# Scores of a token with itself as VectorE products, and a triangular substitution's last columns moved, in a two-layer transformer kernel

## The chip, the cores and the metric

The kernel runs on one core of one Trainium2 chip, in float32. The metric is the device time of one execution in microseconds (us). Five engines work side by side and meet only at semaphores: TensorE (PE, matmuls into the eight PSUM banks), VectorE (DVE), ScalarE (ACT), GpSimd (POOL) and SyncE (SP, which issues most of the DMAs). Each engine executes its own instructions strictly in the order in which they are written, so an instruction that waits for a semaphore holds up all that stand behind it on its engine.

## What is computed

Two transformer layers over 4 batches of 1024 tokens, 256 channels. Layer 0 is a gated delta rule (attention with a recurrent state) and a mixture of 16 routed and 2 shared experts. Layer 1 is a complex linear recurrence and a mixture of 8 experts. The change lies in two places: the delta rule's chunks, where a triangular system has to be solved by substitution, and the linear recurrence, which is

```python
q, k, v, a = (c[..., 0], c[..., 1], c[..., 2], c[..., 3])   # complex, 8 heads x 32
mag2 = a.real * a.real + a.imag * a.imag
a = a * (jax.lax.rsqrt(mag2) * jax.nn.sigmoid(jnp.log(mag2)))
kv = jnp.einsum('blhd,blhe->blhde', k, v)
...
_, h = jax.lax.associative_scan(comb, (a_e, kv), axis=1)     # h_t = a_t h_(t-1) + kv_t
y = jnp.einsum('blhd,blhde->blhe', q, h)
```

The output of token t is a sum over the tokens s up to t of a score (q_t times the product of the decays a between s and t, times k_s) with the values v_s. The term s = t has no decay in it: its score is the plain product q_t k_t, summed over the 32 channels of a head.

## The kernel before

The 1024 tokens are worked in 8 segments of 128 tokens, all 4 batches at once (512 columns). A turn of the program does layers 0 and 1 for one segment (part `rest`), the delta rule of the next (`nxt`) and the projections of the one after that (`pre`). A turn takes some 351 us; the last segment's turn has neither `nxt` nor `pre`, and two turns ahead of the first fill the pipeline. After the turns, the second mixture runs as 39 tiles of 256 tokens (the last 740 us), which the change doesn't touch. Order on each engine is the order in which the code is written; between engines semaphores set it (`signal`, `at`, `up`).

In one turn, the stretch that the change touches goes like this.

- **Substitution** (`substitute`, L1177 on DVE; L1746 on POOL). For column t = 1..31 and each of two halves c, POOL multiplies the t x t triangle solved so far with row t, and DVE sums the products into column t. POOL's products of column t wait for DVE's sums of column t-1 of the same half, so the two engines alternate. The table `SUB_STEPS` says which columns stand behind which tile of layer 0's mixture on DVE: 24 and 25 ahead of `down_residual(0)`, 26 and 27 behind it, 28 to 31 behind all residuals. Then `sub_ok` releases a copy through device memory (needed at the end of the turn), and POOL's memsets of four buffers.
- **Residuals** (`down_residual`, L1359 to L1367; `down_norm`). PE makes the mixture's down product batch by batch (L2084); DVE adds each batch to the residual stream and normalises batches 0 to 2 and then 3; PE transposes them (L2094), ACT scales (L804), PE applies `w_in` (L1850, 8 records).
- **Planes.** PE makes 12 planes (24 matmuls in 48 records of L1850): for each half of the heads (hg = 0, 1) the real and imaginary parts of a, q and k. ACT copies each out (L824). DVE turns a into the decay in `for hg in range(HG)`, L1452 to L1459 ("magnitude part" below, one for each hg, with ACT's square root in between).
- **Scores of a token with itself** (`level(hg, 0)`). PE multiplies K and Q of each head and 32-token block, 32x32 by 32x64 (L2158, 128 matmuls for each hg), and DVE keeps the diagonals by a predicated copy (L1409). Ahead of that copy DVE multiplies q with the decay (L1466, L1467, L1469, L1470), where L1469 overwrites q and so waits until PE has read it (`scored`). The four batches' values (`value_columns`, L2111 and L2113, into banks 4 to 7) stand between the batches of hg = 0.
- **Levels** (`level(hg, 1..7)`, 14 passes). DVE updates q, the decay products and k by halves of blocks of 1, 2, 4, ... 64 tokens (L1494 to L1511), PE makes the new scores (L2158), ACT lays the part that counts beside the others (`take_blocks`, L910), and DVE copies it in under a mask (`take_scores`, L1416 and L1422).
- On ACT the order is: planes, the values' copies for batches 0 to 3 (L835, L837), `fill_state(0)` (L843), and only then `take_blocks`.
- **Outputs.** `outputs(0)`, `turn_keys(0)`, `turn_keys(1)`, `state_add(0)` (L2206), the next rows' transposes and `outputs(1)` (L2178, L2183) on PE; ACT takes the results by `take_outputs(0)`, `fill_state(1)` (L843), `take_keys(0)`, `take_keys(1)` (L889).

Of the kernel before, what the change touches and what calls it, by code (L numbers as in the profile page):

```python
# [23 lines left out]
ALU = mybir.AluOpType  # L24
# [3 lines left out]
P = 128  # L28
B, L, D = 4, 1024, 256
# [45 lines left out]
SUB_STEPS = (1, 8, 13, 16, 18, 20, 22, 24, 28)  # L75
# [49 lines left out]
def build(nc, ins, out):  # L125
    with ExitStack() as ctx:
# [132 lines left out]
        def level_table(hg, lev):  # L259
            n = NT >> lev  # L260
            if lev == LEVELS:
# [14 lines left out]
                 for v in (h_tok[:, :, :].rearrange("p b d -> p (b d)"), y2_flat[:, 2 * NT:4 * NT])]  # L276
        first_raws = [score[:, :, :, :, SEG - BLK + i * BLK // 2:SEG - BLK + (i + 1) * BLK // 2] for i in range(HG)]
# [161 lines left out]

        zeroed = signal("zeroed", rest=6)  # L440
# [225 lines left out]
        def _(act):  # L666
# [11 lines left out]
            def turn(seg, rest, nxt, pre):  # L678
# [105 lines left out]
                if rest:  # L784
# [32 lines left out]
                    for hg in range(HG):  # L817
                        Q3, K2, TT = Q3s[hg], K2s[hg], TTs[hg]
                        for c in range(6):
# [112 lines left out]
                    take_outputs(0)  # L932
                    fill_state(1)
                    take_keys(0)
# [100 lines left out]
        def _(dve):  # L1035
# [69 lines left out]
            def turn(seg, rest, nxt, pre):  # L1105
# [186 lines left out]
                if rest:  # L1292
# [108 lines left out]
                    def take_scores(hg, k):  # L1401
# [43 lines left out]
                    for hg in range(HG):  # L1445
# [13 lines left out]
                        dve.tensor_tensor(a2, a2, twice(t1[:, 0]), ALU.mult).then_inc(*up(a_ok, me))  # L1459
                        settle()  # L1460

                    for hg in range(HG):
# [5 lines left out]
                        dve.wait_ge(*at(scored, hg + 1))  # L1468
# [152 lines left out]
                if pre:  # L1621
# [3 lines left out]
                             logit_sub, comb_ok, comb_copied, hid0_ok, x_done, mag_ok, a_ok,  # L1625
# [96 lines left out]
        def _(pool):  # L1722
# [8 lines left out]
            def turn(seg, rest, nxt, pre):  # L1731
# [7 lines left out]
                if nxt:  # L1739
                    pool.wait_ge(*at(n_in, n_in.nxt))  # L1740
                    for t in range(1, CH):
                        for c in range(2):
                            if t > 1:
# [4 lines left out]
                                .then_inc(*up(sub_mul, me))  # L1748
                if rest:
# [45 lines left out]
        def _(pe):  # L1795
# [32 lines left out]
            def turn(seg, rest, nxt, pre):  # L1828
# [202 lines left out]
                if rest:  # L2031
# [84 lines left out]
                    def level(hg, k):  # L2116
# [3 lines left out]
                        if k == 0:  # L2120
                            pe.wait_ge(*at(plane_ok, 6 * HG))
                            if hg:
                                pe.wait_ge(*at(v3_ok, B))
# [377 lines left out]
```

## Time and profile before

| what | value |
|---|---|
| median of 3 runs | 3713.05 us (3710.95 to 3714.19) |
| the profiled execution's own time | 3732.9 us |
| its span, first to last instruction | 3730.7 us |
| PE busy, share of the span | 2893.2 us, 78% |
| DVE busy | 2051.5 us, 55% |
| ACT busy | 1153.9 us, 31% |
| POOL busy | 657.4 us, 18% |
| mean granted TensorE clock | 0.833 of full speed |

The profiled execution is one execution with the recorder on. Busy shares are averages over stages with different limits, so they don't say what one stage waits for. The kernel's stages repeat each turn; one turn (the third segment, about 1000 to 1355 us) is read below, and the last segment's (2814 to 3010 us), which has no substitution in it.

### The profile page before, as it was taken

What the parts mean: (1) busy time and instruction counts of PE and PEld (TensorE: products, weight loads), DVE (VectorE), ACT (ScalarE), POOL (GpSimd) and SP (SyncE); (2) the same over time, 40 slices, a digit from 0 to 9 for tenths busy, and PEclk for the clock granted to TensorE, in tenths of its full rate; (3) what the DMA queues carried; (4) which work ended last, traced back from release to release, by engine and by line L of the source; (5) the groups of instructions that cost most, each with busy time, mean ns of one, the idle gap of its engine ahead of it and who ended that gap; (6) DMA issues with size and microseconds to landing.
All of it is one profiled execution on the core that took longest, in us unless ns stands there. A gap on an engine that the chain in (4) does not pass through costs nothing.

```text
span 3730.7 us, 82066 instructions
## 1 busy us (share of the span) xinstructions
PE 2893.2 (78%) x35840; PEld 2138.0 (57%) x35840; DVE 2051.5 (55%) x4592; ACT 1153.9 (31%) x2228; POOL 657.4 (18%) x682
## 2 busy tenths in 40 slices
PE   4358769877996888698869977886789539999990
PEld 3245457445744664575457545744555538888880
DVE  4445776676668567855776676668444830000004
ACT  0212353144324422432353145324413512222210
POOL 0322400420060016003400520061001000000006
PEclk8678978887797879697978887797779769999995
DMA  2122201311031122012201210121100025556555
GB/s 82 24 57 48 51 2 48 73 30 41 25 72 15 41 47 57 8 41 58 52 2 42 69 40 11 44 72 21 41 28 31 2 85 188 196 190 197 193 162 168
DMA packets 230022, 247.56 MB, mean 66 GB/s; under 512 B 147360, under 2 KB 187168, under 8 KB 227360
## 3 DMA queue, kind: packets, MB, share of 16 engines
q1 hardware_dynamic: 223520, 225.54, 21.1%
q0 software_dynamic: 6144, 16.79, 1.4%
q8 instruction: 282, 4.62, 0.5%
q14 instruction: 76, 0.62, 0.1%
HBM read 196.15 MB, written 46.14 MB: 65 GB/s over the span
## 4 chain that ended last, share of the span: by engine, by line
PE 56%; DVE 20%; ACT 7%; POOL 6%; issue 4%; DMA 1%; SPq 0%; POOLq 0%; DVEq 0%
PE banks L1850 13%; PE banks L2366 7%; PE banks L2385 7%; POOL arena L1746 4%; PE banks L2158 3%; PE banks L2178 2%; PE banks L2183 2%; PE banks L1860 2%; DVE arena L1177 2%; PE banks L1977 2%; POOL arena L1790 2%; PE banks L2113 2%; PE banks L1982 2%; PE banks L1987 1%; PE banks L1956 1%
## 5 line engine op out<-in xcount | busy, mean ns | idle before, releaser
L1746 POOL TENSOR_TENSOR arena<-arena 128x1 f32<-128x1 f32 (+30 forms) x496 | 438.3, 914 | 585.4 <-DMA arena<-n_d 461.3
L1767 POOL DMA_INDIRECT h_d<-h_tok,pos_now x64 | 66.2, 1034 | 1578.3 <-DVE pos_now L1611 1561.2
L2158 PE MATMUL banks<-arena 32*32 32x64 f32 (+2 forms) x6144 | 205.6, 313 | 172.6 <-DVE arena L1511 102.8
L1177 DVE TENSOR_REDUCE arena<-arena 128x1 f32<-128x1 f32 (+30 forms) x496 | 243.5, 502 | 164.2 <-POOL arena L1746 159.6
L1850 PE MATMUL banks<-hT,ring 128*128 128x512 f32 x640 | 313.8, 643 | 7.7 <-DVE arena L1321 7.4
L2158 PEld LDWEIGHTS banks<-arena 32*32 32x32 f32 (+2 forms) x6144 | 184.4, 193 | 212.3 <-DVE arena L1511 117.9
L2158 PE MATMUL banks<-arena,xn 32*32 32x64 f32 (+2 forms) x6144 | 188.9, 310 | 142.5 <-DVE xn L1511 116.6
L2366 PE MATMUL banks<-arena 128*128 128x256 f32 x1248 | 276.9, 380 | 0.0
L2385 PE MATMUL banks<-arena 128*128 128x256 f32 x1248 | 275.7, 379 | 0.0
L1029 ACT ACTIVATE arena<-banks,arena 128x256 f32<-128x256 f32 x312 | 130.7, 470 | 455.9 <-PE banks L2366 455.9
L2158 PEld LDWEIGHTS banks<-arena,xn 32*32 32x32 f32 (+2 forms) x6144 | 173.8, 188 | 160.8 <-DVE xn L1511 126.1
L2366 PEld LDWEIGHTS banks<-arena 128*128 128x128 f32 x1248 | 237.9, 191 | 32.9 <-issue 0.4
L910 ACT ACTIVATE arena<-banks 32x512 f32<-32x512 f32 (+1 forms) x288 | 169.2, 588 | 270.1 <-PE banks L2158 201.9
L2385 PEld LDWEIGHTS banks<-arena 128*128 128x128 f32 x1248 | 234.2, 190 | 30.3
L1850 PEld LDWEIGHTS banks<-hT,ring 128*128 128x128 f32 x640 | 125.8, 204 | 186.7 <-issue 185.9
L1850 PE MATMUL banks<-arena,ring 128*128 128x512 f32 x512 | 224.0, 595 | 6.2 <-ACT arena L811 6.2
L1691 DVE COPY arena<-banks 128x512 f32<-128x512 f32 x39 | 27.0, 691 | 270.2 <-PE banks L2354 270.2
L1790 POOL DMA_INDIRECT arena<-y_d,y_at x64 | 64.9, 1015 | 608.4 <-DMA y_d<-arena 589.2
L1850 PEld LDWEIGHTS banks<-arena,ring 128*128 128x128 f32 x512 | 96.0, 190 | 128.4 <-issue 112.9
L1701 DVE TENSOR_TENSOR arena<-banks,arena 128x512 f32<-128x512 f32 x39 | 27.0, 692 | 249.4 <-PE banks L2385 249.4
L793 ACT ACTIVATE arena<-banks 128x512 f32<-128x512 f32 x80 | 47.8, 597 | 312.5 <-PE banks L1850 312.5
L2084 PE MATMUL banks<-ring,arena 128*128 128x256 f32 x640 | 140.5, 380 | 0.3 <-DVE arena L1321 0.3
(351 smaller groups left out, 5325.3 us busy)
## 6 DMA issues: line engine op xcount, KB each, us to landing
arena<-in_w_ring SPq DMA_DIRECT2D x78, 1024.0 KB, 5.1
ring<-in_w_ring SPq DMA_DIRECT2D x104, 512.0 KB, 4.6
arena<-h_d SPq DMA_DIRECT2D x39, 256.0 KB, 5.3
y_d<-arena SPq DMA_DIRECT2D x39, 256.0 KB, 5.8
n_d<-NA SPq DMA_DIRECT2D x8, 1024.0 KB, 3.8
arena<-n_d SPq DMA_DIRECT2D x16, 512.0 KB, 8.1
u_d<-arena SPq DMA_DIRECT2D x8, 1024.0 KB, 3.8
NA<-u_d SPq DMA_DIRECT2D x32, 256.0 KB, 6.0
```

The source lines that it names most:

```text
L910: ins_ = act.activation(laid_, made, ACT.Copy)
L1029: ins_ = act.activation(hid1[:, i % 2, t], bank[pair][:, half * T1:(half + 1) * T1], ACT.Gelu, bias=b1[:, i % 2, t:t + 1])
L1177: dve.tensor_reduce(Usub[:, c, 0:t, t], part, AX.X, ALU.add).then_inc(*up(sub_sum, me))
L1746: pool.tensor_tensor(part, Usub[:, c, 0:t, 0:t], Nsub[:, c, t, 0:t].unsqueeze(1).to_broadcast([P, t, t]), ALU.mult)\
L1790: pool.indirect_dma_start(out=y_of[:, s % 3, k, b], out_offset=None, in_=y_d, in_offset=spot)\
L1850: i_ = mm(dst, w[:, k, cols_], rhs(src, k), start=(k == 0), stop=(k == n - 1))
L1860: i_ = mm(bank[banks[j]][:, i * D:(i + 1) * D], src[:, k, 2 * j + i, :], w[:, k, :], start=(k == 0), stop=(k == KC - 1))
L1977: i_ = mm(bank[6 + k][q, j * P:(j + 1) * P], WT[:, k, j, q], S0[:, k, (j - c) % B, :], start=True, stop=True)
L2084: i_ = mm(bank[DOWN_BANKS[b]][:, 0:D], hid0[:, i, b, :], downs[d][:, i - first, :], start=(i == 0), stop=(i == TILES0 - 1))
L2158: i_ = mm(bank[4 * hg + h][keys, b * width:(b + 1) * width], K2[rows_, r, b, keys], q, start=(r == 0), stop=(r == 1), skip_group_check=True)
L2366: i_ = mm(bank[t // 2][:, (t % 2) * T1:(t % 2 + 1) * T1], w1[:, i % 2, t // 4, at_:at_ + P], h_cols[:, i % 2, k], start=(k == 0), stop=(k ...
L2385: i_ = mm(bank[4 + i % 2][:, j * D:(j + 1) * D], hid1[:, i % 2, t, j * P:(j + 1) * P], w2[:, i % 2, t // 4, t % 4 * D:(t % 4 + 1) * D], st ...
```

## The change

The scores of a token with itself are no longer made by `level(hg, 0)` on PE. DVE multiplies q and k elementwise into a buffer (`same_token`: freed weight slots of the ring, and hT), two products of 128x1024 for each hg, behind that hg's magnitude part. PE sums each head's 32 channels with the 0/1 table `head_of` (`same_tokens(hg)`, L2142 of the changed file, 16 matmuls 128x4 into bank hg), and the predicated copy reads that sum, spread over 32 columns. On PE the values of batches 0 and 1 now stand between the two `same_tokens`, those of batches 2 and 3 behind `level(0, 1)`. `level(hg, 1)` writes into the banks that hold those sums, so it waits for both predicated copies (`masked`, HG). In the substitution, columns 26 to 28 stand behind all residuals, and 29 to 31 in the recurrence's first part, between DVE's products of q with the decay and their sum, for hg = 0. Three of POOL's memsets now wait for the last residual and stand ahead of its products for column 29. ACT takes the second square root behind plane 9 instead of behind plane 11, and `take_keys(0)` ahead of `fill_state(1)`.

```diff
-SUB_STEPS = (1, 8, 13, 16, 18, 20, 22, 24, 28)
+SUB_STEPS = (1, 8, 13, 16, 18, 20, 22, 24, 26)
+SUB_LATE = 29
...
-                            if n == 3:
-                                mag_sqrt(0)
-                    mag_sqrt(1)
+                            if c == 3:
+                                mag_sqrt(hg)
...
                     take_outputs(0)
+                    take_keys(0)
                     fill_state(1)
-                    take_keys(0)
...
-                    middle = (SUB_STEPS[-2] + SUB_STEPS[-1]) // 2
                     if nxt:
-                        substitute(SUB_STEPS[-2], middle)
+                        substitute(SUB_STEPS[-2], SUB_STEPS[-1])
                     down_residual(0)
-                    if nxt:
-                        substitute(middle, SUB_STEPS[-1])
...
                     if nxt:
-                        substitute(SUB_STEPS[-1], CH)
-                        dve.sem_inc(*up(sub_ok))
+                        substitute(SUB_STEPS[-1], SUB_LATE)
...
+                            dve.wait_ge(*at(scored, hg + 1))
                             dve.copy_predicated(
...
-                                banks_[:, 4 * hg:4 * hg + HP, 0:2 * B * BLK].rearrange("p h (g t) -> p h g t", g=2 * B))\
-                                .then_inc(*up(masked, me))
+                                bank[hg][:, 0:HP * 2 * B].rearrange("p (g h) -> p h g", h=HP).unsqueeze(3)
+                                .to_broadcast([P, HP, 2 * B, BLK])).then_inc(*up(masked, me))
...
                         dve.tensor_tensor(a2, a2, twice(t1[:, 0]), ALU.mult).then_inc(*up(a_ok, me))
+                        dve.wait_ge(*at(plane_ok, 6 * hg + 6))
+                        dve.wait_ge(*at(q_neg, hg + 1))
+                        dve.wait_ge(*at(plane_mm, 8 + 4 * hg))
+                        for r in range(2):
+                            ins_ = dve.tensor_tensor(same_token[hg][r].rearrange("p (c t) -> p c t", c=2),
+                                                     Q3[:, 1 - r:3 - r].rearrange("p c b t -> p c (b t)"),
+                                                     twice(K2s[hg][:, r].rearrange("p b t -> p (b t)")), ALU.mult)
+                        ins_.then_inc(*up(same_ok, me))
...
-                        dve.wait_ge(*at(scored, hg + 1))
+                        if nxt and hg == 0:
+                            substitute(SUB_LATE, CH)
+                            dve.sem_inc(*up(sub_ok))
...
+                    products(1, SUB_LATE)
...
-                    pool.wait_ge(*(at(sub_ok, 1) if nxt else at(ln_var_ok, 3)))
+                    pool.wait_ge(*at(ln_var_ok, 3))
...
+                    products(SUB_LATE, CH)
...
+                            pe.wait_ge(*at(masked, HG))
...
+                    pe.wait_ge(*at(plane_ok, 6 * HG))
+                    same_tokens(0)
+                    value_columns(0)
+                    value_columns(1)
+                    same_tokens(1)
+                    level(0, 1)
+                    value_columns(2)
+                    value_columns(3)
+                    level(1, 1)
+                    for k in range(2, STEPS):
```

The order of instructions at three places, in one turn. First PE, from the last plane to the second level, before (32x64 are the scores of a token with itself, L2111 and L2113 a batch's values, 128x128 the first level):

```order
L2158 MATMUL banks<-arena 32x64 [waits q_neg,plane_ok]
L2158 MATMUL banks<-arena 32x64 x31
L2111 MATMUL banks<-rows,consts 128x512 [waits ring_in3]
L2113 MATMUL banks<-ring,arena 128x512 x2
L2158 MATMUL banks<-arena 32x64 x32
...
L2158 MATMUL banks<-arena,xn 32x64 [waits q_neg,v3_ok,plane_ok]
L2158 MATMUL banks<-arena,xn 32x64 x127
L2158 MATMUL banks<-arena 128x128 [waits q_ready,masked]
```

and the same place in the changed kernel (L2142 the sums by `head_of`, L2129 and L2131 a batch's values, L2180 the levels):

```order
L2142 MATMUL banks<-consts,ring 128x4 [waits same_ok,plane_ok]
L2142 MATMUL banks<-consts,ring 128x4 x15
L2129 MATMUL banks<-rows,consts 128x512 [waits ring_in3]
L2131 MATMUL banks<-ring,arena 128x512 x2
...
L2142 MATMUL banks<-consts,ring 128x4 [waits same_ok]
...
L2180 MATMUL banks<-arena 128x128 [waits q_ready,masked]
L2180 MATMUL banks<-arena 128x128 x31
L2129 MATMUL banks<-rows,consts 128x512 [waits ring_in3]
L2131 MATMUL banks<-ring,arena 128x512 x2
...
L2180 MATMUL banks<-arena,xn 128x128 [waits q_ready,v3_ok,masked]
```

All four values stood ahead of the first level; now two stand behind its first half, and that half waits for `masked`. Second, DVE from the end of the second magnitude part, before:

```order
L1459 TENSOR_TENSOR arena<-arena 128x1024 [waits dve_step]
L1466 TENSOR_TENSOR arena<-arena 128x1024 [waits q_neg,a_ok]
L1467 TENSOR_TENSOR arena<-arena 128x1024 [waits dve_step]
L1469 TENSOR_TENSOR arena<-arena 128x1024 [waits scored,dve_step]
L1470 TENSOR_SCALAR arena<-arena 128x512 [waits dve_step]
L1409 COPY_PREDICATED h_tok<-near_masks,banks 128x1024 [waits zeroed]
```

and in the changed kernel (L1463 the new products, L1179 the sums of the substitution, L1408 the predicated copy):

```order
L1458 TENSOR_TENSOR arena<-arena 128x1024 [waits dve_step]
L1463 TENSOR_TENSOR ring<-arena,xn 128x1024 [waits plane_mm,q_neg,plane_ok]
L1463 TENSOR_TENSOR hT<-arena,xn 128x1024
L1473 TENSOR_TENSOR arena<-arena 128x1024 [waits q_neg,same_ok]
L1474 TENSOR_TENSOR arena<-arena 128x1024 [waits dve_step]
L1179 TENSOR_REDUCE arena<-arena 128x29 [waits sub_mul,dve_step]
L1179 TENSOR_REDUCE arena<-arena 128x29 [waits sub_mul]
L1179 TENSOR_REDUCE arena<-arena 128x30 [waits sub_mul] x2
L1179 TENSOR_REDUCE arena<-arena 128x31 [waits sub_mul] x2
L1478 TENSOR_TENSOR arena<-arena 128x1024 [waits sub_sum]
L1479 TENSOR_SCALAR arena<-arena 128x512 [waits dve_step]
L1408 COPY_PREDICATED h_tok<-near_masks,banks 128x1024 [waits scored,zeroed]
```

The wait for `scored` moved from q's sum to the predicated copy, and three columns of the substitution came in ahead of both. Third, ACT at the outputs, before (L882 `take_outputs`, L843 `fill_state(1)`, L889 `take_keys`):

```order
L882 ACTIVATE arena<-banks 128x512 [waits y_mm] x2
L843 ACTIVATE arena<-H 32x4x64 x8
L889 ACTIVATE arena<-banks 128x256 [waits kt_mm]
L889 ACTIVATE arena<-banks 128x256 x3
L889 ACTIVATE xn<-banks 128x256 [waits kt_mm]
```

and in the changed kernel, with the same three lines as L884, L845 and L891:

```order
L884 ACTIVATE arena<-banks 128x512 [waits y_mm] x2
L891 ACTIVATE arena<-banks 128x256 [waits kt_mm]
L891 ACTIVATE arena<-banks 128x256 x3
L845 ACTIVATE arena<-H 32x4x64 x8
L891 ACTIVATE xn<-banks 128x256 [waits kt_mm]
```

The first four copies of keys moved ahead of the eight of the state. At the start of the stretch, ACT's order is the same in both but for the second square root: all values' copies, then `fill_state(0)`, then `take_blocks`.

## Rows read from the trace of the kernel before

All times are us from the start of the span. Timeline rows: start, duration from first start to last end, engine, line, operation, output and inputs, count, and in brackets how long the engine was idle before it and what ended that.

**Rows 1.** Chain that ended last, third segment: start, length, engine and line.

```profile
1104.11 20.88 PE banks L1850 x48
...
1146.64 1.24 DVE arena L1469
```

**Rows 2.** Timeline of DVE, third segment.

```profile
1092.90 0.41 DVE L1359 TENSOR_TENSOR xn<-banks,gates 128x256 f32<-128x256 f32 x1
...
1109.04 1.16 DVE L1177 TENSOR_REDUCE arena<-arena 128x31 f32<-128x961 f32 x1 [1.04 <-POOL arena L1746]
...
1118.93 1.23 DVE L1452 TENSOR_TENSOR arena<-arena 128x1024 f32<-128x1024 f32 x1 [0.28 <-ACT arena L824]
...
1121.37 3.35 DVE L1456 RECIPROCAL arena<-arena 128x512 f32<-128x512 f32 x1
1126.33 0.69 DVE L1458 TENSOR_TENSOR arena<-arena 128x512 f32<-128x512 f32 x1 [1.60 <-ACT arena L815]
...
1137.97 1.22 DVE L1469 TENSOR_TENSOR arena<-arena 128x1024 f32<-128x1024 f32 x1 [7.18 <-PE banks L2158]
...
1149.56 0.69 DVE L1494 TENSOR_TENSOR arena<-arena 128x512 f32<-128x512 f32 x1
...
1155.69 1.30 DVE L1416 COPY_PREDICATED h_tok<-near_masks,arena 128x512 f32<-128x512 int32 x1
```

**Rows 3.** Timeline of PE, third segment.

```profile
1072.22 17.53 PE L2084 MATMUL banks<-ring,arena 128*128 128x256 f32 x80
...
1137.80 1.12 PE L2111 MATMUL banks<-rows,consts 1*128 1x512 f32 x2
1138.85 1.98 PE L2113 MATMUL banks<-ring,arena 128*128 128x512 f32 x4
...
1146.46 2.10 PE L2158 MATMUL banks<-arena 32*128 32x128 f32 x64
...
1155.83 3.50 PE L2158 MATMUL banks<-arena 32*128 32x128 f32 x64 [4.16 <-DVE arena L1511]
```

**Rows 4.** Timeline of PE, last segment (no substitution).

```profile
2814.71 17.21 PE L2084 MATMUL banks<-ring,arena 128*128 128x256 f32 x79
...
2844.05 20.87 PE L1850 MATMUL banks<-arena,ring 128*128 128x512 f32 x48 [0.78 <-ACT arena L811]
```

**Rows 5.** Timeline of POOL, third segment.

```profile
1076.45 13.83 POOL L1746 TENSOR_TENSOR arena<-arena 128x625 f32<-128x625 f32 x8 [0.21 <-DVE arena L1177]
1096.48 12.52 POOL L1746 TENSOR_TENSOR arena<-arena 128x841 f32<-128x841 f32 x6 [6.20 <-DVE arena L1177]
...
1114.11 3.51 POOL L1756 MEMSET arena<- 128x4096 f32 x1
```

**Rows 6.** Timeline of ACT, third segment, planes to first level.

```profile
1118.15 0.69 ACT L824 ACTIVATE arena<-banks,cols 128x512 f32<-128x512 f32 x1 [1.03 <-PE banks L1850]
...
1140.87 0.60 ACT L835 ACTIVATE arena<-banks 128x512 f32<-128x512 f32 x1 [2.88 <-PE banks L2113]
...
1141.62 2.94 ACT L843 ACTIVATE arena<-H 32x256 f32<-32x256 f32 x8
1148.68 2.38 ACT L910 ACTIVATE arena<-banks 32x512 f32<-32x512 f32 x4 [4.13 <-PE banks L2158]
```

**Rows 7.** Timeline of DVE, last segment.

```profile
2848.50 1.22 DVE L1452 TENSOR_TENSOR arena<-arena 128x1024 f32<-128x1024 f32 x1 [13.63 <-ACT arena L824]
...
2889.56 0.69 DVE L1494 TENSOR_TENSOR arena<-arena 128x512 f32<-128x512 f32 x1
```

**Rows 8.** Timeline of PE, third segment, at the outputs.

```profile
1238.64 1.96 PE L2206 MATMUL banks<-arena 128*32 128x64 f32 x64 [2.88 <-ACT arena L889]
...
1241.94 0.61 PE L2178 MATMUL banks<-arena 128*128 128x128 f32 x4
```

**Rows 9.** Stretches: length; PE, PEld, DVE, ACT, POOL busy; granted clock; DMA share, GB/s.

```profile
1150.00:1152.00 2.00, 1.68 (x60) 1.48 (x53) 2.00 (x4) 1.31 (x3) 0.00 (x0) 1.00 0.04 8
...
1156.00:1158.00 2.00, 2.00 (x44) 2.00 (x48) 1.97 (x3) 0.00 (x0) 0.00 (x0) 0.56 0.30 54
```

More of the change, by code:

```diff
@@ L438, in build @@
         rt_exp = signal("rt_exp", rest=1)
+        same_ok = signal("same_ok", rest=2)
         zeroed = signal("zeroed", rest=6)
@@ L1737, in settle, with products @@
                     pool.wait_ge(s.handle, s.count)
-                if nxt:
-                    pool.wait_ge(*at(n_in, n_in.nxt))
-                    for t in range(1, CH):
+                def products(first, end):
+                    for t in range(first, end):
                         for c in range(2):
@@ L1755, in turn @@
                         pool.memset(near_score.rearrange("p h b r t -> p (h b r t)"), 0.0).then_inc(*up(zeroed, me))
+                if nxt:
+                    products(SUB_LATE, CH)
+                if rest:
+                    if nxt:
+                        pool.wait_ge(*at(sub_ok, 1))
                     pool.memset(score[:, :, :, :, :].rearrange("p h b r t -> p (h b r t)"), 0.0).then_inc(*up(zeroed, me))
-                    pool.wait_ge(*at(plane_mm, 6 * HG))
+                    pool.wait_ge(*at(scored, HG))
                     pool.wait_ge(*at(v_mm, B))
@@ L2114, in value_columns, with same_tokens @@
                         i_.then_inc(*up(v_mm))
+                    def same_tokens(hg):
+                        pe.wait_ge(*at(same_ok, hg + 1))
+                        for b in range(B):
+                            for c in range(2):
+                                at_ = (2 * b + c) * HP
+                                for r in range(2):
+                                    t = slice(c * NT + b * SEG, c * NT + (b + 1) * SEG)
+                                    i_ = mm(bank[hg][:, at_:at_ + HP], same_token[hg][r][:, t], const("head_of"),
+                                            start=(r == 0), stop=(r == 1))
+                        i_.then_inc(*up(scored))
                     def level(hg, k):
@@ L2119, in level @@
                         lev = k - 1
[L2120 to L2121 removed]
+                        if lev:
+                            pe.wait_ge(*at(k_ready, 2 * lev + hg - 1))
+                        if lev == 0:
+                            pe.wait_ge(*at(masked, HG))
                             if hg:
                                 pe.wait_ge(*at(v3_ok, B))
[L2124 to L2133 removed]
+                        elif lev <= INNER:
+                            pe.wait_ge(*at(block_ok, 2 * (lev - 1) + hg + 1))
+                        else:
+                            pe.wait_ge(*at(laid_middle, hg + 1))
+                        pe.wait_ge(*at(q_ready, 2 * lev + hg + 1))
                         for b in range(B):
                             for r in range(2):
[L2136 removed]
+                                for x in range(2 * HP if lev == INNER else HP):
                                     h = x % HP
@@ L2159, in level @@
                                             start=(r == 0), stop=(r == 1), skip_group_check=True)
-                            if k == 0 and hg == 0:
-                                if b == B - 1:
-                                    i_.then_inc(*up(scored))
-                                value_columns(b)
-                        if k or hg:
-                            i_.then_inc(*up(scored))
+                        i_.then_inc(*up(scored))
                     def outputs(hg):
@@ L2210, in state_add @@
                         i_.then_inc(*up(r_mm))
-                    for k in range(STEPS):
+                    pe.wait_ge(*at(plane_ok, 6 * HG))
[8 more added lines that the diff above has]
+                    for k in range(2, STEPS):
                         for hg in range(HG):
```

22 lines of the change are left out of this document (5 added, 17 removed).

## Prediction

> **What bounds it now.** I read the chain of waits first, then the timelines of the engines that it names, for one turn. In the changed stretch the chain is handed from one engine to another: PE makes the twelve planes without a gap, and some 40 us on DVE's sums are its links [rows 1]. On DVE the reader is to see three things [rows 2]. The last residual starts at 1092.90, though PE's product for it was done at 1072.22 + 17.53 = 1089.75 [rows 3]: the substitution's columns 26 and 27 stood ahead of it. DVE then waits 7.18 us for PE's scores of a token with itself, until 1137.97. From 1149.56 on it runs the 14 levels without waiting for anyone, so what moves that start moves the whole rest of the turn. ACT, which must lay the first level's blocks before DVE can copy them at 1155.69, waits 4.13 us for PE ahead of them [rows 6]: it has slack now.
>
> **The change, part by part.** I call the start of the levels on DVE the start; before it is 1149.56 in the third segment, and M, the end of the second predicated copy, is the same moment.
>
> *Columns off the residuals.* The last segment has no substitution and shows what is left: from the end of the down product (2814.71 + 17.21 = 2831.92) to the first plane it takes 12.13 us [rows 4], against 1104.11 − 1089.75 = 14.36 in the third [rows 1, 3]. The planes come 2.2 us earlier, at 1101.9. Bounds: 2.2 by those rows, 3.15 by the late residual alone (1092.90 − 1089.75). I take 2.2, the like-for-like stretch. Columns 26 to 28 then cost nothing: behind the residuals (about 1092.4) stand one sum of about 0.9, four products at 13.83/8 = 1.73 and a last sum, done near 1101.2, while DVE needs the second plane only at 1106.3 (4.45 us behind the first plane's start, as 2848.50 − 2844.05 in the last segment) [rows 4, 5, 7]. Without that cover they would cost what they take, 8.8 us. POOL's three memsets cover as many columns as the one of 3.51 us [rows 5], and the next products are needed some 25 us later: nothing.
>
> *New products.* A magnitude part takes 2.44 us to its reciprocal, 3.38 with it and 1.97 behind it, 7.8 in all; a product of 128x1024 with its gap takes 1.26 [rows 2]. So: 1106.3 + 7.8 = 1114.1; the wait for the eighth plane until 1118.15 − 2.2 = 1115.9 [rows 6]; two new products, 1118.4; the second part, 1126.2; two products, 1128.7; the two products of q with the decay, 1131.2. Before, those ended at 1137.97 − 7.18 = 1130.8. The 5 us of new products eat the earlier start.
>
> *Columns 29 to 31.* They now stand here. POOL has made column 29's products long before, but column 30's wait for DVE's first sum of 29, so all four products of 30 and 31 lie open: 12.52 us for six, of which these are 1861/2702 by size, 8.6; with a sum of 1.0 ahead and one of 1.16 behind, 10.8 us [rows 2, 5], to 1142.0. Sum, sign and predicated copy take 1149.56 − 1146.64 = 2.9 [rows 1, 2]; the second hg adds 2.5 and 2.9. M is 1150.3, 0.8 later than before. If the copy from 32-fold spread data is dearer than the old one, its nearest dear row is 1.30 for 512 elements [rows 2], 2.6 for 1024, twice 1.3 more; at the other end it costs no more than the old one. I take that, since 128x1024 from PSUM is what it was. The sums on PE cost nothing: 32 records each, at most 0.15 as in 0.61 for four of 128x128 [rows 8], 4.9; from 1123.5, with two values between, PE is done at 1139.4, ten us ahead of M. Without that cover they would cost 9.8.
>
> *The new wait.* The first level waits for M, two batches' values stand behind it on PE, ACT copies values in order ahead of its state rows and of `take_blocks`, and DVE waits for those blocks. In rows: level 3.50 (it is 2.10 when PE came from work, 3.50 behind 4.16 us of idleness [rows 3], and here PE idles for ten); two values at 1140.83 − 1137.80 = 3.0 each, 6.0; the last values' copy and the state rows from 1140.87 to 1144.56, 3.7; blocks 2.4 [rows 3, 6]. That is 15.6 us behind M, and DVE wants the blocks at 1155.69 − 1149.56 = 6.1 behind the start. It waits 9.5 us where it waited none; 8.1 with a level of 2.10. Queued behind it are the levels' remaining work, thus the whole turn. The second half's blocks come 2.4 later and are wanted 7.4 later: no second wait.
>
> On the clock, the trace shows 1.00 granted at 1150 to 1152, and 0.56 at 1156 to 1158, when a level follows 4.16 us of idleness [rows 3, 9]: between the levels of 2.4 and 1.2 GHz. How long it would stay low under the values no row here shows; between nothing and all of their 6.0 us again.
>
> *Keys ahead of the state on ACT.* PE waits 2.88 us for those copies at 1238.64, and the state rows take 2.94 [rows 6, 8]. The copies also wait for the keys' own transposes, so I take 2.4 off, between 0 and 2.88. In the last segment no transposes lie behind the sum on PE and the next outputs soon wait for the state rows: 1.5. The square root's place costs nothing: DVE's sum for it is there some 2 us behind 1118.4, and ACT comes to it two planes of 20.87/12 = 1.74 behind the eighth, with its two copies at about 1120.7; a later sum would hold up the last two planes by as much.
>
> *Sum.* A segment with substitution: +0.8 + 9.5 − 2.4 = +7.9; seven of them +55.3. The last: DVE from 2848.50 comes to 2858.1 (eighth plane), 2860.6, 2868.4, 2870.9, 2873.4, and M at 2881.7 in place of 2889.56 [rows 7], 7.9 earlier; the chain of 2.10 + 6.0 + 3.7 + 2.4 = 14.2 then makes it wait 8.1, so +0.2, less 1.5: −1.3. Together **+54 us**. The profiled execution took 3732.9 us by its own clock and would take 3787; the median of the runs is 3713.05, so **3767**. A difference under 0.2% (7.4 us) can't be told from none.
>
> **Rivals.** *No wait for the blocks* (ends faster). Place: DVE's first masked copy in the levels; price 9.5 us a segment. If ACT laid the first blocks within 7.7 us of M (6.1, and the 1.6 that the rest gains), the change would be even, and below it faster; with no wait at all, 7 × (0.8 − 2.4) − 7.9 − 1.5 = −21, 3692 us. For it: ACT's 4.13 us of slack now [rows 6]. Against: values, copies and blocks alone are 12.1. 7%.
>
> *Late columns at half price.* If POOL's products ran ahead, six sums would cost about 6.5, not 10.8: 4.3 off, 7 × 3.6 − 1.3 = +24, 3737. Against: each product waits for the sum of the column before it. 6%.
>
> *The values at the low clock.* If TensorE stays low through both values, the wait grows by up to 6.0 a segment: 7 × 13.9 − 1.3 = +96, 3809; a dear predicated copy would go the same way by up to 2.6. For it: 0.56 behind 4.16 us [rows 3, 9], and ten us here. The Trainium skill, "TensorE: Matmul & The Clock Gate", section "Why this matters for your kernels", advises against idle gaps between bursts because TensorE falls back to the half clock. The trace agrees with the fall (0.56); the rule speaks against this change, and by it the first level and some of the values run slowly. 15%.
>
> *Even*: part of the wait hidden by what I don't see, the gains of 2.4 and 7.9 making up the rest, within 7.4 us of 3713. 4%.
>
> **Numbers.** My forecast, the wait with values at full clock or briefly low, has 68%; its own range is 3747 (planes 3.15 earlier, level 2.10: 7 × 5.1 − 1.3 = +34) to 3790 (half of the values' extra, 7 × 10.9 = +76). The range for 8 in 10 leaves out the faster and the even case and the dearest end: 3736 to 3800. Slower 68 + 6 + 15 = 89%, same 4%, faster 7%.
>
> **What would show it.** After: the first plane some 12 us behind the down product; DVE's products ending near 29 us behind the first plane and six sums in 11 us behind them; PE idle for ten us ahead of the first level; DVE idle 8 to 10 us, by ACT's `take_blocks`, ahead of its first copy in the levels, in all eight segments; `state_add(0)` some 2.4 us sooner behind the outputs. The forecast is wrong if that one idle row is short, or if the values fill the gap ahead of the first level.

## The result, and the profile after

| | before | after |
|---|---|---|
| median of 4 runs each | 3713.62 us | 3792.93 us (3785.21 to 3803.88) |
| profiled execution: time, span | 3732.9, 3730.7 us | 3794.19, 3792.4 us |
| mean granted TensorE clock | 0.833 | 0.815 |

The ratio is 1.0214 (1.0187 to 1.0241): slower, inside the range of 3736 to 3800, 26 us above the forecast and 3 us above its own range of 3747 to 3790. Spans differ by 61.7 us, medians by 79.3.

The timeline of DVE, third segment, shows the start of the levels (L1503) and what stands ahead of it and behind it.

```profile
1126.80 1.57 DVE L1451 TENSOR_TENSOR arena<-arena 128x1024 f32<-128x1024 f32 x1 [4.02 <-ACT arena L827]
1128.40 2.39 DVE L1452 TENSOR_TENSOR arena<-arena 128x512 f32<-128x512 f32 x1
...
1136.54 2.35 DVE L1463 TENSOR_TENSOR ring<-arena 128x1024 f32<-128x1024 f32 x2
...
1151.63 1.97 DVE L1179 TENSOR_REDUCE arena<-arena 128x29 f32<-128x841 f32 x2
...
1161.35 1.16 DVE L1179 TENSOR_REDUCE arena<-arena 128x31 f32<-128x961 f32 x1 [1.04 <-POOL arena L1755]
1162.65 1.22 DVE L1478 TENSOR_TENSOR arena<-arena 128x1024 f32<-128x1024 f32 x1
1163.91 2.50 DVE L1479 TENSOR_SCALAR arena<-arena 128x512 f32<-128x512 f32 x1
...
1171.42 0.43 DVE L1479 TENSOR_SCALAR arena<-arena 128x512 f32<-128x512 f32 x1
...
1173.08 0.69 DVE L1503 TENSOR_TENSOR arena<-arena 128x512 f32<-128x512 f32 x1
...
1189.21 1.32 DVE L1415 COPY_PREDICATED h_tok<-near_masks,arena 128x512 f32<-128x512 int32 x1 [9.91 <-ACT arena L912]
```

The first masked copy of the levels, which waited for nobody in [rows 2], now waits 9.91 us for ACT's blocks. PE in the same segment, and then ACT, show why:

```profile
1093.70 17.53 PE L2102 MATMUL banks<-ring,arena 128*128 128x256 f32 x80
...
1116.11 5.40 PE L1868 MATMUL banks<-hT,w_in 128*128 128x512 f32 x8 [1.71 <-ACT hT L807]
1122.29 20.87 PE L1868 MATMUL banks<-arena,ring 128*128 128x512 f32 x48 [0.78 <-ACT arena L814]
...
1173.10 3.80 PE L2180 MATMUL banks<-arena 32*128 32x128 f32 x64 [12.76 <-DVE arena L1408]
...
1178.08 1.98 PE L2131 MATMUL banks<-ring,arena 128*128 128x512 f32 x4
...
1270.99 1.17 PE L2223 MATMUL banks<-arena 128*32 128x64 f32 x64 [0.43 <-ACT arena L891]
```

```profile
1183.07 0.60 ACT L837 ACTIVATE arena<-banks 128x512 f32<-128x512 f32 x1 [2.09 <-PE banks L2131]
1183.56 0.38 ACT L839 ACTIVATE arena<-banks 128x256 f32<-128x256 f32 x1
1183.83 2.94 ACT L845 ACTIVATE arena<-H 32x256 f32<-32x256 f32 x8
1186.79 4.80 ACT L912 ACTIVATE arena<-banks 32x512 f32<-32x512 f32 x8
```

The level is done on PE at 1176.90, but ACT takes its blocks at 1186.79, behind the fourth value's copies and the state rows. At the outputs the wait for the keys is 0.43 us where it was 2.88 [rows 8].

The length of that wait differs between segments. From the start of the levels to the first masked copy (6.1 us of it is DVE's own work) the eight segments take 16.04, 21.11, 16.13, 21.11, 16.06, 18.33, 18.14 and 21.11 us; before, 6.13 to 6.14 in each. The stretches of PE tell the short and the long one apart: first the third segment, from the end of the idleness, then the second (columns as in [rows 9]).

```profile
1168.00:1172.00 4.00, 0.00 (x0) 0.00 (x0) 3.90 (x5) 0.00 (x0) 0.00 (x0) 0.50 1.45 165
1172.00:1176.00 4.00, 2.90 (x52) 2.90 (x56) 3.93 (x7) 0.00 (x0) 0.00 (x0) 0.50 0.85 79
1176.00:1180.00 4.00, 4.00 (x27) 1.69 (x19) 3.23 (x8) 0.00 (x0) 0.00 (x0) 0.80 0.00 0
```

```profile
810.00:814.00 4.00, 2.90 (x52) 2.90 (x56) 3.93 (x7) 0.00 (x0) 0.00 (x0) 0.50 1.17 94
814.00:818.00 4.00, 4.00 (x24) 1.85 (x17) 3.23 (x8) 0.00 (x0) 0.00 (x0) 0.50 0.00 0
818.00:822.00 4.00, 4.00 (x5) 0.83 (x3) 0.00 (x0) 0.87 (x2) 0.00 (x0) 0.50 0.48 131
```

In both TensorE has stood still for 12.8 us and the granted clock is 0.50 (1.2 GHz) when the level begins. In the third it rises during the first value; in the second it stays at 0.50 through both. Idleness alone does not decide it: in the last segment PE idles only 1.45 us ahead of the level, behind its sums of 128x4, and the clock is 0.50 there too, through both values.

```profile
2936.00:2940.00 4.00, 2.55 (x45) 2.46 (x49) 3.70 (x5) 0.00 (x0) 0.00 (x0) 0.50 0.00 0
```

Per stretch, summed over the seven segments with a substitution, after less before in us: end of the down product to first plane −22.9; first plane to start of the levels +35.3; start to first masked copy +84.0; outputs to first state addition −17.3; from the second state addition to the next down product −22.4; all others −6.2. The last segment takes 9.1 more and the stretch ahead of the first segment 1.75. The −22.4 lies in code that the change leaves alone; against the same profile of before, the twelve kernels below show −13.4 to −28.0 there, e4 with before's own code −28.0. So it belongs to that one execution of before, 19.3 us above its kernel's median. Without it the rows give 61.3 + 22.4 = +84, near the +79 of the medians.

### The profile page after: what moved, and what is told of

Its sections match the earlier page's. It is cut to its first block, busy times and chain, and to the rows that moved or that the text cites. A ratio compares the mean times of both kernels' runs of the same rounds, so it can differ in the third digit from the quotient of the medians.

```text
span 3792.4 us, 74938 instructions
## 1 busy us (share of the span) xinstructions
PE 2941.3 (78%) x32256; PEld 2164.5 (57%) x32256; DVE 2110.2 (56%) x4624; ACT 1154.8 (30%) x2228; POOL 660.0 (17%) x682
## 4 chain that ended last, share of the span: by engine, by line
PE 57%; DVE 20%; ACT 8%; POOL 4%; issue 4%; DMA 1%; SPq 0%; DVEq 0%; POOLq 0%
PE banks L1868 13%; PE banks L2392 7%; PE banks L2411 7%; PE banks L2102 3%; POOL arena L1755 2%; PE banks L2180 2%; PE banks L2195 2%; PE banks L2200 2%; PE banks L1878 2%; POOL arena L1808 2%; PE banks L1995 2%; PE banks L2000 2%; PE banks L2005 1%; PE banks L2131 1%; PE banks L1974 1%
## 5 line engine op out<-in xcount | busy, mean ns | idle before, releaser
L2180 PE MATMUL banks<-arena 32*128 32x128 f32 (+2 forms) x4096 | 181.0, 371 | 240.3 <-DVE arena L1408 83.6
L1179 DVE TENSOR_REDUCE arena<-arena 128x1 f32<-128x1 f32 (+30 forms) x496 | 243.0, 502 | 162.6 <-POOL arena L1755 157.8
L2180 PEld LDWEIGHTS banks<-arena 32*128 32x128 f32 (+2 forms) x4096 | 166.6, 245 | 252.7 <-DVE arena L1520 85.5
L2180 PE MATMUL banks<-arena,xn 32*128 32x128 f32 (+2 forms) x4096 | 162.5, 346 | 126.3 <-DVE xn L1520 114.9
L2180 PEld LDWEIGHTS banks<-arena,xn 32*128 32x128 f32 (+2 forms) x4096 | 149.6, 227 | 145.4 <-DVE xn L1520 127.6
```

The costliest lines, as they stand in the source:

```text
L1179: dve.tensor_reduce(Usub[:, c, 0:t, t], part, AX.X, ALU.add).then_inc(*up(sub_sum, me))
L2180: i_ = mm(bank[4 * hg + h][keys, b * width:(b + 1) * width], K2[rows_, r, b, keys], q, start=(r == 0), stop=(r == 1), skip_group_check=True)
```

## The experiments

A stretch "behind M" is from the start of the levels to the first masked copy. Each ratio is to runs of the kernel before made beside the experiment; their medians lie between 3710.95 and 3715.07 us.

**Is it the wait, and is it the values behind the level?** e1: the kernel after with all values ahead.

```diff
                     same_tokens(1)
-                    level(0, 1)
                     value_columns(2)
                     value_columns(3)
+                    level(0, 1)
                     level(1, 1)
```

> The changed kernel with the values of batches 2 and 3 ahead of the first level on TensorE, nothing else altered. Theory 1 (the loss is VectorE's wait for the first level's blocks, because two values and their copies on ScalarE stand between the level and the blocks): VectorE's time from the start of the levels to its first masked copy falls from 16 to 21 us a segment to about 6.1, and the time falls by 8 times 10 to 15 us, some 100 us, to about 3694, below the kernel before. Theory 2 (the loss is the new products and the late columns of the substitution on VectorE, and the wait would come back elsewhere): it stays above 3750.

Measured 3715.04, ratio to before 1.001 (0.9998 to 1.0022): the whole loss is gone by these lines. The stretch behind M is 6.1 to 7.6 us in the seven segments, and 15.6 in the last, where no late columns give PE time for the values. The wait is the cause; what the rest of the change gains is about nothing, not the 20 us of theory 1.

**Which queue makes it?** e5: PE's order as in after, ScalarE's changed.

```diff
-                    for b in range(B):
+                    take_values((0, 1))
...
+                        if k == 1 and hg == 1:
+                            take_values((2, 3))
                         take_blocks(k, hg)
```

> The kernel after with one thing moved on ScalarE: its copies of the values of batches 2 and 3 stand behind its copies of the first level's first four blocks, not ahead of them; PE's order is unchanged. Theory 1, the wait for the blocks is a queue on ScalarE (the blocks' level is done on PE some 3.6 us behind M, but ScalarE stands at the values): DVE's first masked copy comes 6 to 7 us behind M in all segments in place of 16 to 21; the second half's blocks, whose level stands behind both values on PE, are now late instead, by 2 to 7 us at the second masked copy; the sum about 6 us a segment less than after, 7 x 6 + 9 = 50 off, 3742. Theory 2, PE's own order makes the wait and ScalarE only follows it: within 10 us of 3793, because the wait moves to the second masked copy as it is.

Measured 3732.67, ratio 1.005 (1.0033 to 1.0066). The stretch behind M is 6.36 us in all eight. The second masked copy, 7.5 behind the first in after, is now 9.0 to 9.2 or 14.15 behind it. The time is 9 us below theory 1's 3742. DVE in the third segment:

```profile
1161.65 1.30 DVE L1421 COPY_PREDICATED h_tok<-near_masks,arena 128x512 f32<-128x512 int32 x1
...
1170.70 1.31 DVE L1421 COPY_PREDICATED arena<-near_masks,arena 128x512 f32<-128x512 int32 x1 [0.66 <-ACT arena L916]
```

Three quarters of the loss, 60 of 79 us, stood in ScalarE's queue, in copies that nobody needed yet; the 18 us that are left against e1 are PE's order, by which the second half's blocks are late.

**Is it the granted clock that makes 16 and 21?** e6 and e12: 18 and 12 matmuls that nobody reads, in PE's idle stretch (12 below).

```diff
                     same_tokens(1)
+                    if nxt:
+                        for _ in range(12):
+                            mm(bank[3][:, :], const("ident"), rhs(uT, 0), start=True, stop=True)
                     level(0, 1)
```

> The kernel after with 18 matmuls of 128x512 that nobody reads, behind the sums of the second half and ahead of the first level, in the idle stretch of 12.8 us, in segments with a substitution. In after the level takes 3.80 us in all segments and DVE waits 16.1 or 21.1 us from M to its first masked copy, 21.1 where both values run at 3.78. Theory 1, the granted clock makes the difference between the two: level 2.1 and values 3.0 each in the seven segments, first masked copy 14 to 15 us behind M in all of them, 7 x 3.5 = 25 us less, 3768; the last segment stays at 21.1 or 16.1. Theory 2, the two lengths come from something else (ScalarE, DMA): 16 to 21 us as before, and the time within 8 us of 3793, or longer by the matmuls that outlast the idle stretch.

One run, 3806.34: the 18 outlasted the stretch by 4.4 us in the third segment, and the masked copy stood 18.3 to 21.8 behind M in the seven segments. From the level's start on PE, though, it was 14.0 in all seven. So fewer:

> As e6_warm, but with 12 unread matmuls of 128x512 in place of 18: there the 18 took 17.39 us, outlasted the idle stretch by 4.4 us, and from the level's start on PE to DVE's first masked copy it was 14.0 us in place of 16.1 to 21.1. Twelve should end about a microsecond ahead of M. Theory 1, the granted clock makes the wait 16 to 21 in after: the first masked copy stands 14.0 to 14.5 behind M in all seven segments, 7 x 4 = 28 us less than after, 3765. Theory 2, the clock is not it, or TensorE falls back at once: 16 to 21 as in after, 3793 within 8.

Measured 3777.59, ratio 1.0183 (1.0166 to 1.02). The stretch behind M is 14.01 or 14.02 in all seven segments and 21.10 in the last, which has no such matmuls. Its stretches, and PE's level and first value:

```profile
1156.00:1160.00 4.00, 4.00 (x11) 1.69 (x9) 3.90 (x5) 0.00 (x0) 0.00 (x0) 1.00 1.36 166
1160.00:1164.00 4.00, 3.30 (x68) 2.11 (x67) 3.93 (x7) 0.00 (x0) 0.00 (x0) 1.00 0.86 77
```

```profile
1148.19 12.24 PE L2236 MATMUL banks<-arena,consts 128*128 128x512 f32 x24
1161.13 2.10 PE L2180 MATMUL banks<-arena 32*128 32x128 f32 x64 [0.70 <-DVE arena L1408]
...
1164.00 1.98 PE L2131 MATMUL banks<-ring,arena 128*128 128x512 f32 x4
```

The level takes 2.10 us where it took 3.80. The clock is shown as the second part of the wait: 28.8 us over seven segments by the rows (the profiled spans differ by 25.6, the medians by 15.3, with runs from 3768.6 to 3789.0). The Trainium skill, "TensorE: Matmul & The Clock Gate", section "Why this matters for your kernels", advises against idle gaps between bursts; the traces of after and e12 agree in the seven segments. The last segment of after, where the clock is low behind 1.45 us of idleness, is not a case of it.

**Is the sign on DVE stretched by GpSimd?** The sign is L1479, a `tensor_scalar` that writes a part of q negated. e7 moves a memset.

```diff
                     if nxt:
-                        pool.wait_ge(*at(sub_ok, 1))
+                        pool.wait_ge(*at(masked, HG))
                     pool.memset(score[:, :, :, :, :]...
```

> The kernel after with one wait on GpSimd changed: its memset of 128x4096 (3.51 us) starts behind DVE's second predicated copy in place of behind the last sum. Theory 1, the sign on DVE (2.50 us in after, 0.43 in the second half) is stretched by that memset beside it: 0.43 again, M 2.07 earlier in seven segments, and the memset then lies beside tensor_tensor work of the first level that stands ahead of DVE's wait: 7 x 2.07 = 14.5 less, 3778. Theory 2, the sign's first execution is long by itself, or the memset stretches other work by as much: 3793 within 6.

Measured 3759.69, ratio 1.0124 (1.011 to 1.014). In the third segment:

```profile
1149.60 1.22 DVE L1478 TENSOR_TENSOR arena<-arena 128x1024 f32<-128x1024 f32 x1
1150.85 0.43 DVE L1479 TENSOR_SCALAR arena<-arena 128x512 f32<-128x512 f32 x1
```

From the first plane to M it is 13.6 us less over seven segments, as theory 1 said. The stretch behind M is shorter as well, 15.5 to 18.5 us in place of 16 to 21 (−9.1 in all); PE idles 2 to 4 us less ahead of the level in five segments, but 3.5 more in the seventh, where the stretch is shorter all the same, and the reason stays open. Theory 1 thus had the sign right and the sum too small: the medians differ by 33.

**What do the late columns cost?** e2: after, no column late.

```diff
-SUB_LATE = 29
+SUB_LATE = CH
```

> The changed kernel with columns 29 to 31 of the substitution done behind the residuals with columns 26 to 28, ahead of the magnitude parts. Theory 1: the start of the levels comes some 8 us sooner behind the planes (10.9 us of late columns and some 4 us of contention with GpSimd gone, 6 us lost ahead of the magnitude part), the wait for the blocks stays at 10 to 15 us, and the time is about 3735, still slower than before. Theory 2: the time comes back to the kernel before or below it, at most 3713.

Measured 3784.37, ratio 1.0181 (1.016 to 1.0202): hardly anything, against both theories. DVE, ACT and PE in the third segment:

```profile
1135.03 1.23 DVE L1451 TENSOR_TENSOR arena<-arena 128x1024 f32<-128x1024 f32 x1
```

```profile
1137.02 0.63 ACT L818 ACTIVATE arena<-arena 128x512 f32<-128x512 f32 x1 [5.49 <-DVE arena L1452]
```

```profile
1138.27 8.83 PE L1868 MATMUL banks<-arena,ring 128*128 128x512 f32 x16 [2.56 <-ACT arena L827]
```

The columns now hold up DVE's first magnitude part, which starts 13.3 us behind the first plane (1121.71) where it was 4.5 in after; ACT waits for it at its square root, and the planes queued behind that on ACT hold up PE. The cost went to another place. e4 shows the same on before.

```diff
                     if nxt:
-                        substitute(SUB_STEPS[-2], middle)
+                        substitute(SUB_STEPS[-2], SUB_STEPS[-1])
                     down_residual(0)
-                    if nxt:
-                        substitute(middle, SUB_STEPS[-1])
```

(with 26 in place of 28 as the last of `SUB_STEPS`.)

> The kernel before with columns 26 to 31 of the substitution behind all residuals, ahead of the magnitude parts, the only part of the change in it. If only the residuals count: the first plane 3.15 us sooner in seven segments, 22 us less, about 3691. Rival: the magnitude part starts some 12 us behind the first plane instead of 6, ScalarE's first square root, which stands between planes 3 and 4, waits for it, and TensorE waits some 3 us for free banks, so that the gain is lost again: about 3710.

Measured 3719.06, ratio 1.0007 (0.9994 to 1.002): the planes come 23.6 us earlier over seven segments, the levels 36.6 later behind them, and ACT waits 5.59 us at the square root.

e10 takes one column off the late ones instead (`SUB_LATE = 30`, on top of e1).

> The kernel after with all four values ahead of the first level (as e1_values_ahead, 3715.0) and with columns 30 and 31 late in place of 29 to 31. Theory 1, the late columns stand open on DVE, two sums and the products of a column less: M comes 4 to 5 us earlier in seven segments, from which the wait for the blocks takes back 1 to 3 where values and ScalarE's copies are then just too late: 3685 to 3705. Theory 2, the 5 us between planes and M come from the new products and the stretched sums alone, not from the columns: 3715 within 6.

Measured 3705.49, ratio 0.9984 (0.9975 to 0.9994). First plane to M: 46.6 us in place of 50.8 to 52.4, 33 less over seven; behind M 8.4 to 11.7, 17 more than in e1. So the late columns stand open, and half of what their place gives comes back as a wait for the values.

**Keys ahead of the state, alone on before** (e3).

```diff
                     take_outputs(0)
+                    take_keys(0)
                     fill_state(1)
-                    take_keys(0)
```

> The kernel before with ScalarE's copies of the first keys ahead of the second state rows, the only part of the change in it. By the trace of the changed kernel TensorE's first sum into the state stands 2.45 us sooner behind the outputs, and the second outputs another 0.4: 8 times 2.5 to 2.9, some 20 to 23 us less, about 3692. Rival: what is won there is lost in a wait of the second outputs for the state rows, no difference.

Measured 3697.59, ratio 0.9953 (0.9938 to 0.9969). Outputs to first state addition: 12.25 us for 14.70, −17.2 over seven.

**Versions that beat both.** e9: before, keys first, no column ahead of a residual, and columns 30 and 31 where DVE waits for PE's scores.

```diff
-SUB_STEPS = (1, 8, 13, 16, 18, 20, 22, 24, 28)
+SUB_STEPS = (1, 8, 13, 16, 18, 20, 22, 24, 26)
+SUB_LATE = 30
...
+                        if nxt and hg == 0:
+                            substitute(SUB_LATE, CH)
+                            dve.sem_inc(*up(sub_ok))
                         dve.wait_ge(*at(scored, hg + 1))
```

> The kernel before, with PE's scores as they were, and three things: the keys ahead of the state rows on ScalarE; no column of the substitution ahead of a residual; columns 30 and 31 (not 29 to 31) in the stretch where DVE waits 7.18 us for PE's scores, with the products of column 30 made ahead. Theory 1, the parts of the change other than the same-token scores are each worth what the segments show, and cost nothing where DVE waits anyway: keys -16 (as measured alone), planes 3.2 us earlier and starts 3 us earlier in seven segments, -21; 3676. Theory 2, late columns cost in full wherever they stand (some 6.5 us for two): the wait of 7.18 covers them only in part, 3690 to 3700, no better than the keys alone (3697.6).

Measured 3679.53, ratio 0.9912 (0.9898 to 0.9926). The planes come 23.3 us earlier over seven segments and only 9.5 of it is lost again before M, 1.4 a segment: columns in a stretch where DVE waits anyway are nearly free.

e11 mends the change itself: `SUB_LATE = 30`, e7's memset, and

```diff
                     value_columns(2)
-                    value_columns(3)
                     level(0, 1)
+                    value_columns(3)
                     level(1, 1)
```

with ScalarE's `take_values((0, 1, 2))` first and `take_values((3,))` behind the first blocks.

> The kernel after with four corrections: columns 30 and 31 late in place of 29 to 31; the values of three batches ahead of the first level on PE, the fourth between its halves; ScalarE's copies of the fourth value behind the first level's first blocks; the memset of e7. Theory 1, the change's loss is queueing and order, not the products on DVE: no wait in either half (first masked copy 6.4 behind M, the second 7.5 behind it), M 4.2 + 2.1 us earlier than in e5_act_order (3732.7) in seven segments, and the 1.6 to 6.7 of its second half gone in eight: 3732.7 - 44 - 25 = 3664, ahead of both kernels and of e9 (3679.5). Theory 2, what is taken off M is given back as a wait, since PE and ScalarE need their time for the values anyway (e10 gave back 2.3 to 5.5 us): 3685 to 3710.

Measured 3664.24, ratio 0.9876 (0.9856 to 0.9896), the fastest. Behind M it is 6.36 or 6.37 us in four segments, 7.48 in one, and 10.3 to 10.5 in segments 2, 6 and the last; the second copy stands 7.5 behind the first in all.

e13 asks what the products on DVE are worth beside PE's scores: e9 with e7's memset.

> The kernel of e9 (PE's same-token scores, keys first, columns 30 and 31 late; 3679.5) with the memset of e7: GpSimd's 128x4096 behind DVE's second predicated copy. In e9 the sign on DVE took 2.50 us beside that memset, and then DVE waited 1.83 us for PE's scores of the second half. Theory 1, that wait takes back what the sign gives (2.07 - 1.83 = 0.2 a segment): 3678 within 5, and the 15 us by which e11_three_values (3664.2) is ahead of e9 come from the products on DVE in place of PE's scores. Theory 2, the stretched sign is on the path: 7 x 2.07 = 14.5 less, 3665, level with e11, and the products on DVE bring nothing of their own.

Measured 3683.29, ratio 0.9929 (0.9915 to 0.9943). The sign is 0.43, but the wait for PE's scores of the second half grows from 1.83 to 3.38, and another operation of the same kind, in the levels, is now stretched. GpSimd's next two memsets, which in e9 are done 5 us ahead of the levels, are queued behind the moved one and run beside it:

```profile
1132.88 1.22 DVE L1469 TENSOR_TENSOR arena<-arena 128x1024 f32<-128x1024 f32 x1 [3.38 <-PE banks L2167]
...
1141.06 1.92 DVE L1509 TENSOR_SCALAR arena<-arena 128x256 f32<-128x256 f32 x1
```

```profile
1139.28 3.55 POOL L1769 MEMSET ring<- 128x2048 f32 x2
```

So 1.55 of the sign's 2.07 us comes back as the wait for PE, and 1.62 more is lost in the levels: with PE's scores and the memset in this place, the sign's time is not to be had. e11 is 19 us faster than e13 and 15 faster than e9; e9 and e13 have the other parts of the change but for the earlier second square root, for which DVE waits 1.95 us in e13, and they also differ in the order of the values and of ScalarE's copies. 7 × 1.62 = 11 of the 19 us are the stretched operation of e13. What the products on DVE are worth by themselves is not isolated.

## Why the prediction was right, and where its sizes were off

The mechanism was right: the first level behind M, values behind it, blocks behind the values on ACT, and the whole turn behind DVE's first masked copy. By its own steps, per segment:

- **Columns off the residuals**, 2.2 forecast, 3.3 measured. The step "I take 2.2, the like-for-like stretch" failed: in the last segment `w_in` takes 6.45 us, in the third 5.40 (6.47 and 5.62 in before), so the two are not alike; the other bound, 3.15, was nearer.
- **New products.** Forecast to end 29.3 us behind the first plane, measured 29.3 (1151.6 − 1122.29). The magnitude part took 2.05 us longer beside GpSimd's products (L1451 and L1452 above), but the wait for the eighth plane covered it.
- **Late columns.** 10.8 forecast, 10.9 measured (1151.63 to 1162.51); the rival at half price is out.
- **Sum, sign and copy** behind them, 2.9 forecast, 5.1 measured. Here a term was missing: I priced the three memsets that moved up, not the fourth (3.51 us in [rows 5]), which now starts as the columns end and stretches the sign from 0.43 to 2.50; e7 shows it. With it M is 1.8 later a segment, not 0.8. The trace of before had shown such a stretch: its L1455, a `tensor_scalar`, takes 0.89 in the first half, where it ends 0.28 behind one of the memsets, and 0.43 in the second:

```profile
1112.39 0.89 DVE L1455 TENSOR_SCALAR arena<-arena 128x512 f32<-128x512 f32 x1
...
1120.91 0.43 DVE L1455 TENSOR_SCALAR arena<-arena 128x512 f32<-128x512 f32 x1
```

```profile
1111.20 1.80 POOL L1753 MEMSET arena<- 128x2048 f32 x1
```

- **The wait**, 9.5 forecast; 9.91 by DVE's idle row in the third segment, 12.0 more than before on the mean. The chain's sum at full clock, 2.10 + 6.0 + 3.7 + 2.4 = 14.2 behind M, is the 14.0 of e12. In after the chain is 18.1 long on the mean, 2.5 above the 15.6 of the forecast, which had the level alone at the low clock. These 2.5 are the rival "values at the low clock", which was priced at up to 6.0 and came true in part: by some 0.5 in three segments, by some 2.6 in two and by 5.5 in two.
- **Keys ahead of the state**: 2.4 forecast, 2.5 measured, also alone (e3).
- **The last segment**, −1.3 forecast, +9.1 measured. "The sums on PE cost nothing" was worked out for the segments with late columns. Here nothing stands on DVE between, two values at 3.78 and 3.54 us stand between the sums on PE, and DVE waits for them:

```profile
2936.27 1.29 DVE L1408 COPY_PREDICATED arena<-near_masks,banks 128x1024 f32<-128x1024 int32 x1 [3.74 <-PE banks L2142]
2937.59 0.69 DVE L1503 TENSOR_TENSOR arena<-arena 128x512 f32<-128x512 f32 x1
```

```profile
2888.93 6.45 PE L1868 MATMUL banks<-hT,w_in 128*128 128x512 f32 x8 [1.44 <-ACT hT L807]
...
2923.17 3.78 PE L2131 MATMUL banks<-ring,arena 128*128 128x512 f32 x4
...
2928.88 3.54 PE L2131 MATMUL banks<-ring,arena 128*128 128x512 f32 x4
...
2937.61 3.80 PE L2180 MATMUL banks<-arena 32*128 32x128 f32 x64 [1.45 <-DVE arena L1408]
```

M comes 4.1 earlier, not 7.9, and the wait behind it is 15.0, not 8.1, with the values again at the low clock.

So of the 30 us between the sum (+54) and the rows (+84), 7 × 2.5 = 17.5 are the clock under the wait, 10.4 the last segment, 7 × 1.0 = 7 the memset less the earlier planes, and −5 small change elsewhere.

The ends of the forecast's own range were also added up wrongly. The two terms named with the lower end give 7.9 − 0.95 − 1.4 = 5.55 a segment, not 5.1, so 3751 and not 3747. The upper end, 7 × 10.9 − 1.3 = +75, is 3788 and not 3790. The measured 3793 lies above it either way; only the wider range, 3736 to 3800, holds it.

What stays open: why TensorE's clock rises during the first value in some segments and stays low through both in others. The idle time ahead of the level does not sort them: 12.8 us in the five with 16 and with 21, 10.9 and 7.2 in the two with 18, and 1.45 in the last, with 21.

## What to carry to other kernels

When an instruction is made to wait for something later, walk the queue of every engine downstream: the copies that ScalarE did ahead of the blocks cost more than PE's own order, and reordering them gave back 60 of 79 us. Put late work where its engine waits anyway, and check who is next to wait: moved whole (e2, e4) the columns only changed whom they held up, split by one column (e9) they were nearly free. A moved memset on GpSimd has a price on VectorE, its own or that of the memsets queued behind it (e13): look for the `tensor_scalar` that then runs beside it.

## What the runs showed of the hardware

A `tensor_scalar` on DVE did not run beside a memset on GpSimd, while a `tensor_tensor` did. In after the memset ran from 1162.62 to 1166.13; L1478 beside it took its usual 1.22, and the sign that began at 1163.91 ended at 1166.41, just behind the memset. GpSimd's rows:

```profile
1125.27 4.98 POOL L1755 TENSOR_TENSOR arena<-arena 128x841 f32<-128x841 f32 x2
...
1162.62 3.51 POOL L1774 MEMSET arena<- 128x4096 f32 x1 [1.30 <-DVEq L1477]
```

Beside a product on GpSimd (1125.27 to 1130.25) a `tensor_tensor` does suffer: 2.39 for 0.69. Its inputs both lie in SBUF. Beside other products L1362, with both inputs in SBUF too, took 0.56 to 0.62 for 0.42, while L1361, which reads one input from PSUM, kept its 0.42. The Trainium skill, "SBUF — State Buffer", section "Who interferes with whom", says that DVE and GpSimd share a pair of ports as an exclusive lock: DVE's two-input operations collide with GpSimd's reads and not with its plain writes, and operations in a two-port mode, which `tensor_scalar` can enter, with both. All rows here agree, e13's included.

TensorE's granted clock fell even while PE was issuing: in the kernel after it was 0.50 at 1147 to 1151, as the 32 sums of 128x4 gave way to the first value, and the value's four records took 3.71 us there and 1.98 five us later.

```profile
1147.00:1151.00 4.00, 4.00 (x9) 2.18 (x10) 3.93 (x4) 0.00 (x0) 0.00 (x0) 0.50 0.00 0
```

```profile
1143.93 4.34 PE L2142 MATMUL banks<-consts,ring 128*128 128x4 f32 x32 [0.78 <-ACT xn L827]
...
1150.20 3.71 PE L2131 MATMUL banks<-ring,arena 128*128 128x512 f32 x4
...
1154.89 1.98 PE L2131 MATMUL banks<-ring,arena 128*128 128x512 f32 x4
```
